# Normalised input, q and k of a windowed-attention layer turned by DMA transposes from ScalarE's queue

**Profiler page.** How to read it: one execution, slowest core, us unless ns; L and a number is a source line. 1 busy time by engine, 2 the same in 40 slices (tenths; PEclk the granted TensorE clock), 3 DMA queues, 4 the chain that set the end, 5 groups by cost and what they waited for, 6 DMA issues and landing times.

```text
span 3423.5 us, 58058 instructions; the slowest of 8 cores (3415.0 to 3423.5 us)
## 1 busy us (share of the span) xinstructions
PE 3149.4 (92%) x19328; PEld 1524.5 (45%) x19328; DVE 1577.9 (46%) x2884; ACT 1199.1 (35%) x2111; POOL 107.5 (3%) x192
## 2 busy tenths in 40 slices
PE   0136999999999999999999999999999999999998
PEld 0012444444444444444444444445444444444443
DVE  1013545364554536365454536455453636535353
ACT  0112424243342425343342424334242534334241
POOL 0000000000000000000000000000000000000000
PEclk9967999999999999999999999999999999999999
DMA  9998465555547455554646555454645555454452
GB/s 126 153 143 192 132 200 161 173 191 160 176 136 231 133 178 186 164 181 141 212 136 197 167 176 189 148 186 137 221 142 176 185 164 174 142 199 133 140 171 96
DMA packets 185948, 569.01 MB, mean 166 GB/s; under 512 B 20608, under 2 KB 20608, under 8 KB 168320
## 3 DMA queue, kind: packets, MB, share of 16 engines
q1 hardware_dynamic: 158144, 441.55, 41.0%
q0 software_dynamic: 27520, 123.74, 14.9%
HBM read 558.92 MB, written 60.82 MB: 181 GB/s over the span
## 4 chain that ended last, share of the span: by engine, by line
PE 90%; another core or an unknown queue 5%; DMA 3%; DVE 1%; issue 0%; ACT 0%; DVEq 0%; POOL 0%; ACTq 0%; SPq 0%; POOLq 0%
PE psB L270 39%; PE psA L241 19%; PE psB L360 10%; PE psA L360 9%; PE psA L339 6%; PE psA L296 2%; PE psA L315 2%; PE psA L255 2%; DMA WA<-wvT_s 1%; DMA WD<-wdT_s 1%; DMA WA<-wkT_s 1%; PE psA L326 1%; PE psB L228 1%; DVE STAT L566 0%
## 5 line engine op out<-in xcount | busy, mean ns | idle before, releaser
L270 PE MATMUL psB<-XN,WGU 128*128 128x512 bf16 x6144 | 1389.1, 379 | 0.0
L270 PEld LDWEIGHTS psB<-XN,WGU 128*128 128x128 bf16 x6144 | 582.7, 98 | 671.2
L241 PE MATMUL psA<-WA,XN 128*128 128x512 bf16 x3072 | 682.0, 383 | 100.2 <-DMA WA<-wqT_s 40.5
L634 DVE SCALAR_TENSOR_TENSOR HID<-TH,psB 128x512 bf16<-128x512 f32 x384 | 264.1, 688 | 565.4 <-ACT TH L477 559.3
L241 PEld LDWEIGHTS psA<-WA,XN 128*128 128x128 bf16 x3072 | 301.3, 99 | 475.4 <-issue 126.7
L477 ACT ACTIVATE TH<-psB 128x512 f32<-128x512 f32 x384 | 232.2, 605 | 584.1 <-PE psB L270 583.7
L628 DVE TENSOR_TENSOR HID<-psB,HID 128x512 bf16<-128x512 f32 x384 | 264.7, 689 | 217.0 <-PE psB L270 203.2
L490 ACT ACTIVATE PT<-psA 128x512 bf16<-128x512 f32 x496 | 256.1, 604 | 95.0 <-PE psA L296 94.7
L436 ACT ACTIVATE SQ<-psA 128x512 f32<-128x512 f32 x256 | 152.3, 595 | 253.9 <-PE psA L241 229.8
L594 DVE TENSOR_REDUCE STAT<-SQ 128x8 f32<-128x512 f32 x256 | 175.0, 684 | 129.3 <-ACT SQ L436 121.6
L339 PE MATMUL psA<-WA,AOF 128*128 128x512 bf16 x1024 | 231.4, 379 | 0.0
(11 more groups left out here) (52 smaller groups left out, 1932.0 us busy)
## 6 DMA issues: line engine op xcount, KB each, us to landing
WGU<-wgT_s SPq DMA_DIRECT2D x384, 256.0 KB, 2.7
WGU<-wuT_s SPq DMA_DIRECT2D x384, 256.0 KB, 2.7
WD<-wdT_s SPq DMA_DIRECT2D x96, 512.0 KB, 5.7
WA<-wdT_s SPq DMA_DIRECT2D x96, 512.0 KB, 5.0
WA<-wvT_s SPq DMA_DIRECT2D x32, 1024.0 KB, 8.1
WA<-wkT_s SPq DMA_DIRECT2D x32, 1024.0 KB, 8.2
XE<-x POOLq DMA_DIRECT2D x16, 2048.0 KB, 13.9
WA<-wqT_s SPq DMA_DIRECT2D x32, 1024.0 KB, 5.9
```

The costliest lines, as they stand in the source:

```text
L241: i = t.matmul(bank(tc), XN[g % 2][:, 512 * dc + 128 * tc:512 * dc + 128 * tc + 128], WA[slot][:, 512 * dc:512 * dc + 512], start=(dc == 0 ...
L270: i = t.matmul(bank(b), w[:, 128 * dc:128 * dc + 128], XN[g % 2][:, 512 * dc:512 * dc + 512], start=(dc == 0), stop=(dc == DCN - 1))
L634: v.scalar_tensor_tensor(hid, TH[:, o:o + 512], 1.0, bank(4 + hc % 2), ALU.add, ALU.mult).then_inc(gt_done, 1)
```

**Old kernel.**

| | before |
|---|---|
| time, median of 3 runs | 3432.96 us (3430.74 to 3490.35) |
| profiled execution: its time, its span | 3425.0 us, 3423.5 us |
| granted TensorE clock, share of full speed | 0.983 |
| PE (TensorE matmuls) busy | 3149.4 us, 92% |
| DVE (VectorE), ACT (ScalarE) busy | 46%, 35% |
| DMA engines, hardware queue and software queue | 41.0%, 14.9% |
| L228, L255: transposes of input, and of q and k, matmuls | 512, 1024 |
| L451: ACT copies one turned block of q or k out of PSUM | 3.76 us for 4 |
| PE in the chain of work that ended last | 90% |

**Task.**

```python
# x: 32 x 2048 x 1024, 16 heads of 64, window of 128 keys, FFN of 3072
xn = _layernorm(x, axis=-1)
q = _l2norm(proj(Wq)); k = _l2norm(proj(Wk)); v = proj(Wv)
attn = jnp.einsum('bhqd,bhkd->bhqk', q, k)
attn = jax.nn.softmax(attn + bias[None], axis=-1)   # bias: alibi and window
out = jnp.einsum('bhqk,bhkd->bhqd', attn, v)
s = jnp.einsum('btd,ed->bte', out.transpose(0, 2, 1, 3).reshape(B, T, D), Wo)
gate = jnp.einsum('bsd,hd->bsh', xn, wg)
up = jnp.einsum('bsd,hd->bsh', xn, wu)
g = _silu(jnp.einsum('bsh,dh->bsd', jax.nn.silu(gate) * up, wd))
return x + s * g
```

**Change tried.** The transposes of the input, q and k leave TensorE, and with them the PSUM banks they used and ScalarE's copies. ScalarE issues a DMA transpose from TM to XN, QF or KF for each block instead, 128 x 1024 bf16 each. Everything that waited for a transpose or its copy now waits for the DMA: for q and k on one semaphore, for all four blocks. The filling is shared out anew: after q 2 halves instead of 3 + 2, after k 4 instead of 3 + 2, behind each block's second attention product 3 instead of 2.

```diff
-AFTER_Q, AFTER_QT, AFTER_K, AFTER_KT = 3, 2, 3, 2
-AFTER_QK0, AFTER_QK1, AFTER_AV, AFTER_AT, AFTER_WO = 2, 3, 2, 1, 1
+AFTER_Q, AFTER_K = 2, 4
+AFTER_QK0, AFTER_QK1, AFTER_AV, AFTER_AT, AFTER_WO = 2, 3, 3, 1, 1
...
# TensorE
                 project("q", g, 0)
                 project("q", g, 1)
                 fill(AFTER_Q)
-                qk_transpose("q", g)
-                fill(AFTER_QT)
                 if g < LAST:
                     project("k", g + 1, 0)
                     project("k", g + 1, 1)
-                    fill(AFTER_K)
-                    qk_transpose("k", g + 1)
-                    fill(AFTER_KT)
+                fill(AFTER_K)
                 for qb in range(TCN):
                     attend(g, qb, fill)
                 fill(HALVES)
-                down(g, 0, 0, 1)
-                if g + 2 < NTILES:
-                    xn_transpose(g + 2)
-                down(g, 0, 1, 6)
+                down(g, 0, 0, 6)
                 down(g, 1, 0, 6)
...
# ScalarE
+            def xn_transpose(g):
+
                 for tc in range(TCN):
+                    a.wait_ge(ln_ap, 4 * g + tc + 1)
+                    if g > 1 and tc == 0:
+                        a.wait_ge(up_done, HCN * (g - 1))
+                    a.dma_start_transpose(XN[g % 2][:, :].rearrange("p (dc t) -> p dc t", dc=DCN)
+                                          [:, :, 128 * tc:128 * tc + 128],
+                                          TM[:, 1024 * tc:1024 * tc + 1024]).then_inc(xt_ld[tc], 16)
...
+            def qk_transpose(kind, g):
+
                 dst = QF if kind == "q" else KF[g % 2]
+                if kind == "q" and g > 0:
+                    a.wait_ge(qk_done, QK_END[g - 1])
                 for tc in range(TCN):
+                    a.wait_ge(nrm_done, nu_n(kind, g, 1, tc) + 1)
+                    a.dma_start_transpose(dst[:, :].rearrange("p (ec t) -> p ec t", ec=DCN)
+                                          [:, :, 128 * tc:128 * tc + 128],
+                                          TM[:, 1024 * tc:1024 * tc + 1024]).then_inc(kt_ld, 16)
...
                 norms("q", g)
+                qk_transpose("q", g)
                 fill(AFTER_Q)
-                qk_evict("q", g)
-                fill(AFTER_QT)
                 if g < LAST:
                     norms("k", g + 1)
-                    fill(AFTER_K)
-                    qk_evict("k", g + 1)
-                    fill(AFTER_KT)
+                    qk_transpose("k", g + 1)
+                fill(AFTER_K)
...
# VectorE, before it writes normalised k to TM; the same for its other writes to TM
                         elif kind == "k":
-                            v.wait_ge(kt_done, kt_n("q", g - 1, tc) + 1)
+                            v.wait_ge(kt_ld, 16 * (kt_n("q", g - 1, 3) + 1))
```

More of the change, by code:

```diff
@@ L182, in wd_slot @@
             return (WD[0][:, :], WD[1][:, :], WA[2][:, 0:2048], WA[2][:, 2048:4096])[j % 4]
-        XT_BANK = (4, 6, 5, 7)
         eb_ld, id_ld, x0_ld, x_ld, xe_ld = (mk("eb_ld"), mk("id_ld"), mk("x0_ld"), mk("x_ld"),
@@ L194, in build_nc @@
         wd_cast = [mk(f"wd{i}_cast") for i in range(6)]
+        xt_ld = [mk(f"xt_ld{i}") for i in range(4)]
+        kt_ld = mk("kt_ld")
         out_st = mk("out_st")
-        xt_done, pj_done, kt_done = mk("xt_done"), mk("pj_done"), mk("kt_done")
+        pj_done = mk("pj_done")
         qk_done, av_done, at_done = mk("qk_done"), mk("av_done"), mk("at_done")
         wo_done, ga_done, up_done, dn_done = mk("wo_done"), mk("ga_done"), mk("up_done"), mk("dn_done")
-        ln_rt, xn_ev, sq_done, rt_done, kt_ev, v_ev = (mk("ln_rt"), mk("xn_ev"), mk("sq_done"),
-                                                       mk("rt_done"), mk("kt_ev"), mk("v_ev"))
+        ln_rt, sq_done, rt_done, v_ev = mk("ln_rt"), mk("sq_done"), mk("rt_done"), mk("v_ev")
         ex_done, ao_ev, s_ev, th_done, yt_done = (mk("ex_done"), mk("ao_ev"), mk("s_ev"),
@@ L219, in take @@
                     t.wait_ge(*holder.pop(b))
[L221 to L232, removed]
             def project(kind, g, eh):
@@ L237, in project @@
                 for tc in range(TCN):
-                    t.wait_ge(xn_ev, 4 * g + tc + 1)
+                    t.wait_ge(xt_ld[tc], 16 * (g + 1))
                     take(tc)
@@ L247, in project @@
                                   (nrm_done, nu_n(kind, g, eh, tc) + 1))
[L249 to L259, removed]
             def ffn_half(g, j):
@@ L286, in attend @@
                     if ci == 0 and qb == 0:
-                        t.wait_ge(kt_ev, kt_n("q", g, 3) + 1)
+                        t.wait_ge(kt_ld, 16 * (kt_n("q", g, 3) + 1))
                     if kc == TCN:
-                        t.wait_ge(kt_ev, kt_n("k", g + 1, 3) + 1)
+                        t.wait_ge(kt_ld, 16 * (kt_n("k", g + 1, 3) + 1))
                     for b in range(4):
@@ L369, in pe_program @@
             t.wait_ge(id_ld, 16)
-            xn_transpose(0)
-            xn_transpose(1)
             t.wait_ge(ones_done, 2)
@@ L376, in pe_program @@
             project("k", 0, 1)
-            qk_transpose("k", 0)
             for g in range(NTILES):
@@ L417, in ln_root @@
                              [:, :, 1], AF.Sqrt, bias=CST[:, 0:1]).then_inc(ln_rt, 1)
-            def xn_evict(g):
+            def xn_transpose(g):
                 for tc in range(TCN):
[L421 to L425, removed]
+                    a.wait_ge(ln_ap, 4 * g + tc + 1)
[4 more added lines that the diff above has]
+                                          TM[:, 1024 * tc:1024 * tc + 1024]).then_inc(xt_ld[tc], 16)
             def norms(kind, g):
@@ L443, in norms @@
                         a.activation(st(8 + r, 8), st(r, 8), AF.Sqrt).then_inc(rt_done, 1)
-            def qk_evict(kind, g):
+            def qk_transpose(kind, g):
                 dst = QF if kind == "q" else KF[g % 2]
+                if kind == "q" and g > 0:
+                    a.wait_ge(qk_done, QK_END[g - 1])
                 for tc in range(TCN):
[L448 to L454, removed]
+                    a.wait_ge(nrm_done, nu_n(kind, g, 1, tc) + 1)
+                    a.dma_start_transpose(dst[:, :].rearrange("p (ec t) -> p ec t", ec=DCN)
+                                          [:, :, 128 * tc:128 * tc + 128],
+                                          TM[:, 1024 * tc:1024 * tc + 1024]).then_inc(kt_ld, 16)
             def v_evict(g):
@@ L519, in act_program @@
                 ln_root(g)
-                xn_evict(g)
+                xn_transpose(g)
             v_evict(0)
@@ L523, in act_program @@
             norms("k", 0)
-            qk_evict("k", 0)
+            qk_transpose("k", 0)
             for g in range(NTILES):
@@ L551, in act_program @@
                 if g + 2 < NTILES:
-                    xn_evict(g + 2)
+                    xn_transpose(g + 2)
                 epilogue(g, 0)
@@ L578, in ln_apply @@
                 if g == 1:
-                    v.wait_ge(xt_done, tc + 1)
+                    v.wait_ge(xt_ld[tc], 16)
                 elif g > 1:
@@ L604, in norms @@
                         if kind == "k" and g == 0:
-                            v.wait_ge(xt_done, 4 + tc + 1)
+                            v.wait_ge(xt_ld[tc], 32)
                         elif kind == "k":
-                            v.wait_ge(kt_done, kt_n("q", g - 1, tc) + 1)
+                            v.wait_ge(kt_ld, 16 * (kt_n("q", g - 1, 3) + 1))
                         elif g == 0:
-                            v.wait_ge(kt_done, kt_n("k", 0, tc) + 1)
+                            v.wait_ge(kt_ld, 16 * (kt_n("k", 0, 3) + 1))
                         elif g < LAST:
-                            v.wait_ge(xt_done, 4 * (g + 1) + tc + 1)
+                            v.wait_ge(xt_ld[tc], 16 * (g + 2))
                         else:
@@ L658, in attend @@
                 if g < LAST:
-                    v.wait_ge(kt_done, kt_n("k", g + 1, qb) + 1)
+                    v.wait_ge(kt_ld, 16 * (kt_n("k", g + 1, 3) + 1))
                 else:
-                    v.wait_ge(kt_done, kt_n("q", g, qb) + 1)
+                    v.wait_ge(kt_ld, 16 * (kt_n("q", g, 3) + 1))
                 for par in range(2):
@@ L809, in sp_program @@
                 load_wa("o", g, 0)
-                refill(AFTER_Q + AFTER_QT)
+                refill(AFTER_Q)
                 if g < LAST:
@@ L813, in sp_program @@
                 load_wa("o", g, 1)
-                refill(AFTER_K + AFTER_KT)
+                refill(AFTER_K)
                 for j in range(4):
                     load_wd(g, j)
-                refill(HALVES - AFTER_Q - AFTER_QT - AFTER_K - AFTER_KT - 4)
+                refill(HALVES - AFTER_Q - AFTER_K - 4)
                 if g < LAST - 1:
```

**Effect.** The kernel now needs 10.3% more time.

The changed kernel takes 3,790.84 us (median of 4, 3,775.57 to 3,887.2) against 3,431.85 us for the kernel before beside it: 1.1033 of its time, 95% interval 1.0991 to 1.1075.

The account below looks back on a forecast made before the run. TensorE was taken to bound the kernel: 86 us saved at most (3,347 us), but q's late transposes make it 7 us per tile worse after the gain, about 110 us: 3,540 us, range 3,350 to 3,850.

Parts of the forecast that it names:

- the sum: Whole kernel: 5.35 us per tile saved against q's transposes ending some 12 us late, 7 us per tile worse, about 110 us.
- TensorE's saving: TensorE's stream: three sets of 32 transposes removed per tile, 5.35 us per tile, 86 us over 16 tiles, at most.
- the wait in the middle of k's projection: Before k's second half: TensorE needs PSUM banks k's normalisation frees, which waits for q's four transposes, some 12 us late.
- the 6 us that the prediction allowed: After q's last normalisation: q's four transposes have about 6 us to land before TensorE needs a bank k's normalisation frees.
- the estimated landing: q's four transposes, after q's last normalisation: 4.5 us each, 18 us for four.
- the estimated 71: Packets of the DMA transposes: 71 ns each, an estimated half of the 142 ns average on the hardware queue.
- ScalarE's issue time and the start: ScalarE's issuing, and transposes sharing DMA engines with weight casts at the start: add to the loss or replace it; no size.
- Turned k: k's DMA transposes: first needed behind some 20 us of other matmuls; no cost given.
- The input's transposes: Input's DMA transposes: have the 40 us of the down projection to land; no cost given.

**Why the prediction was wrong.**

The prediction forecast a slower kernel, 3,540 us; it takes 3,790.84 us, some 360 us more than before instead of 110. The direction was right, and one place of the loss; the sum was too small because two other places, the start and a side effect had no price. That its range, up to 3,850 us, holds the measured time is luck: no term of the sum leads there.

**The main cause of the measured outcome** is that ScalarE does nothing else while it issues the DMA transposes of q and k: 12.10 us for q and 7.14 us for k in the one tile that was read in full (the tile read). The squares for k's normalisation and the tanhs of the FFN stand behind them in its queue, and TensorE waits 10.67 and 4.41 us for the PSUM banks that they free. With the input back on TensorE and only q and k by DMA from ScalarE, the kernel took 1.0711 of the time before; with those same transposes issued from SyncE's queue, 0.9957. With ScalarE held by tiny activations on top of that, no DMA from it at all, it took 1.0182, and TensorE's waits followed the length of the hold just as they do with transposes (5.84 us of hold, 4.28 us of wait; 12.10 and 10.67 in the changed kernel).

**Right: TensorE's saving.** 5.35 us per tile leave TensorE's stream, 86 us in all: 17,792 matmuls are left of 19,328, the 1,536 transposes are gone. It is more than used up.

**Right in size, wrong in cause: the wait in the middle of k's projection.** The prediction said that q's four transposes would land 12 us late, since k may not overwrite TM before. TensorE did wait 10.67 us there in the tile read, 9.7 us in the mean (135.4 us in 14 waits). But ScalarE's hold ended the wait: the last of the four was issued at 1882.0 and landed 9.1 us later, 1.7 us before k was written to TM, and in the whole changed kernel VectorE waited for such a landing three times, 2.5 us in all. When SyncE's weight loads were kept back until the landing (with the input back on TensorE), the last of the four landed 5.5 us after q's last normalisation, inside the 6 us that the prediction allowed, and TensorE still waited 3.92 us, the hold of 5.36 us less 1.44. That the size fits is luck, then. So is the estimated landing, 18 us after q's last normalisation where 15 were measured: a packet of a transpose took 34 ns, not the estimated 71, and without the weight loads beside them it was 5.5 us and not 15.

**The step that failed** is the sum, which held this one wait and the saving; the wait was priced too high (12 us per tile against 9.7). The prediction named ScalarE's issue time and the start as things that "add to that or take its place", and gave them no price. Turned k was taken as harmless because it is first needed behind some 20 us of other matmuls. So it is, but ScalarE, held 7.14 us for its issue, owes TensorE a tanh long before: 4.41 us in the tile read, 64.6 us between 400 and 3,600 us. And the first FFN matmul started 39.6 us later.

**The input's transposes were taken as free**, with the 40 us of the down projection to land. They had the time to land; what they delayed was others. The down projection's weights (the down weights) landed in 10.8 us instead of 5.7, and TensorE waited 85.4 us for them between 400 and 3,600 us. With only the input turned by DMA the kernel took 1.037 of the time before, with 93.7 us of such waits and a first FFN matmul 39 us late. With plain copies of the same pieces in place of all transposes the down weights landed in 6.7 us.

**TensorE slows down behind each long wait,** which the prediction left out: 32 matmuls took 9.31 us instead of 7.07, and 7.1 us were lost so in the tile read. Over the kernel it is about 78 us, an estimate: TensorE's busy time fell only from 3149.4 to 3141.8 us though transposes worth 86 us left it.

**What stays open.** How much of the late start is ScalarE's queue and how much the DMA engines, which are busy nine tenths of the time there, is known in part only: with q and k alone turned by DMA the first FFN matmul came 24 to 30 us late, by core, from ScalarE's queue, and 8 to 16 us late from SyncE's; for the input's transposes no other queue was tried. Nor was the old filling: the change leaves 2 FFN halves of 1.73 us behind q's projection instead of 5, and every run with q and k turned by DMA has the new filling. By these numbers the 3 halves are an estimated 5 us of work that TensorE could have done during ScalarE's hold.

**What to carry to other kernels.**

Here a DMA was nearly free only when an engine that computes nothing issued it: with q's and k's transposes the kernel took 1.0711 of the time before from ScalarE's queue and 0.9957 from SyncE's. Before moving work to DMA, price the issue with the loads that will be in flight, and look at what the issuing engine owes others behind it. A transfer with 40 us to spare can still cost time by delaying a neighbour with none: the input's transposes alone brought 93.7 us of waits for the down weights. A saving on the busiest engine is kept only if no new wait appears; here 5.35 us per tile were saved and, in the tile read, over 30 were added.

**What the runs showed of the hardware.**

**The issue of a DMA transpose takes longer the more the DMA engines have to do.** One of 128 x 1024 bf16 (1,056 packets) held its queue 1.25 us at the least in the changed kernel. With weight loads in flight it was 2.8 us (median of q's), 5.4 us for the input's. Holding the weight loads back until q's transposes had landed brought q's to 1.29 us. At the start of the kernel with only q and k turned by DMA, in a stretch with the DMA engines busy throughout (share 1.01 by the profile), four of k held ScalarE's queue 111.10 us. The Trainium skill's page "DMA: Bandwidth & Descriptors", section "Issuing engines are not separate DMA queues", says that issuing from several engines saves only sequencer time, usually small beside the DMA. Here that time decided: for q's and k's transposes only the issuing queue and their place in its order were changed, and 1.0711 of the time before became 0.9957.

**Turning costs DMA time beyond the packets.** On ScalarE's queue a transpose's packet took 11.3% x 16 x 3774.0 us / 202,752 = 34 ns, a plain copy's of nearly the same size (252 bytes against 248) 7.0% x 16 x 3539.8 us / 199,680 = 20 ns. The Trainium skill's page "Advanced Engine Details and Errata", section "X-Bar Transpose (TRN2)", has transposes as fast as regular DMAs; these runs don't agree, and the kernel with plain copies took 1.0311 of the time before against 1.1033.

**The clock falls in a wait.** The view of windows of the changed kernel, around the 10.67 us wait in the middle of k's projection (us, PE, PEld, DVE, ACT and POOL busy, granted clock, DMA share, GB/s):

```profile
1883.00:1893.67 10.67, 0.00 (x2) 0.03 (x1) 3.60 (x7) 5.42 (x9) 0.00 (x0) 0.74 0.75 170
1893.67:1902.82 9.15, 9.15 (x32) 3.63 (x33) 6.33 (x14) 2.29 (x7) 0.00 (x0) 0.75 0.00 1
1902.82:1909.82 7.00, 7.00 (x33) 3.04 (x32) 3.06 (x7) 0.90 (x3) 0.00 (x0) 1.00 0.59 145
```

TensorE was idle for 10.67 us, and the granted clock of that stretch was 0.74 in the mean; in the 9.15 us after it, it was 0.75, halfway between its levels of 1.2 and 2.4 GHz, and back at 2.4 GHz in the next stretch. The 32 matmuls behind the wait took 9.31 us instead of the 7.07 before.
